# Gate and up products of 12 of 14 chunks as one Strassen step, with the down product in five parts

**Trace summary.** One profiled execution on the slowest core, in us unless ns is written; L12 is line 12 of the kernel. 1 busy time (PEld: TensorE's weight loads), 2 busy tenths in 40 slices (PEclk: granted clock), 3 DMA queues, 4 the chain that ended last, 5 costly groups with the idle time before them and its releaser, 6 DMA issues.

```text
span 744.6 us, 10821 instructions
## 1 busy us (share of the span) xinstructions
PE 718.3 (96%) x4346; PEld 546.2 (73%) x4346; DVE 309.0 (42%) x507; ACT 221.4 (30%) x360; POOL 268.7 (36%) x244
## 2 busy tenths in 40 slices
PE   3999999999999999998999999999999999999998
PEld 1788888888888888875555565567888888888886
DVE  6522211132125576568888857736322111221111
ACT  4421210012110146615656645654112100112100
POOL 5666541045546447610050010203665410356400
PEclk9999999999999999999999999999999999999999
DMA  7121220002212204765674420100212200031011
GB/s 261 44 85 58 72 70 15 1 28 85 71 56 90 92 7 158 168 146 144 149 161 103 112 71 3 45 1 29 85 56 71 71 14 1 6 108 44 1 56 57
DMA packets 19602, 53.93 MB, mean 72 GB/s; under 512 B 2944, under 2 KB 3456, under 8 KB 17920
## 3 DMA queue, kind: packets, MB, share of 16 engines
q1 hardware_dynamic: 19552, 53.23, 24.7%
HBM read 42.48 MB, written 11.14 MB: 72 GB/s over the span
## 4 chain that ended last, share of the span: by engine, by line
PE 90%; DVE 4%; ACT 2%; DMA 1%; issue 1%; POOL 1%; SPq 0%; DVEq 0%; ACTq 0%
PE ps L1075 24%; PE ps L1077 24%; PE ps L1076 24%; PE ps L1314 4%; PE ps L1264 3%; PE ps L1240 2%; ACT probs L738 2%; DVE row_max L982 2%; PE ps L1250 2%; PE ps L1095 1%; PE ps L1327 1%; PE ps L1351 1%; PE ps L1352 1%; PE ps L1358 1%; PE ps L1164 1%
## 5 line engine op out<-in xcount | busy, mean ns | idle before, releaser
L1075 PE MATMUL ps<-xt_hi,gu_hi 128*128 128x512 f32 x448 | 178.5, 398 | 0.2 <-issue 0.2
L1077 PE MATMUL ps<-xt_lo,gu_hi 128*128 128x512 f32 x448 | 176.7, 394 | 0.0
L1076 PE MATMUL ps<-xt_hi,gu_lo 128*128 128x512 f32 x448 | 175.8, 392 | 0.0
L584 POOL TENSOR_TENSOR act_lo<-act_f,act_hi 128x512 fp32r<-128x512 f32 x56 | 72.7, 1298 | 182.6 <-ACT act_hi L686 181.9
L905 DVE TENSOR_TENSOR act_f<-ps,silu_g 128x512 f32<-128x512 f32 x56 | 38.7, 692 | 227.2 <-PE ps L1077 138.5
L676 ACT ACTIVATE silu_g<-ps 128x512 f32<-128x512 f32 x56 | 33.6, 600 | 305.1 <-PE ps L1077 305.1
L1077 PEld LDWEIGHTS ps<-xt_lo,gu_hi 128*128 128x128 f32 x448 | 84.3, 188 | 20.0
L1075 PEld LDWEIGHTS ps<-xt_hi,gu_hi 128*128 128x128 f32 x448 | 84.5, 189 | 19.4 <-issue 1.3
L1076 PEld LDWEIGHTS ps<-xt_hi,gu_lo 128*128 128x128 f32 x448 | 84.4, 188 | 19.2
L738 ACT ACTIVATE probs<-ps 128x1024 f32<-128x1024 f32 x80 | 80.4, 1024 | 56.3 <-PE ps L1250 56.3
L1075 PE MATMUL ps<-wd_hi,act_hi 128*128 128x512 f32 x224 | 88.5, 395 | 0.0
(11 more groups left out here) (105 smaller groups left out, 857.2 us busy)
## 6 DMA issues: line engine op xcount, KB each, us to landing
raw<-w_gu SPq DMA_DIRECT2D x28, 512.0 KB, 3.2
stacks<-staged SPq DMA_DIRECT2D x32, 256.0 KB
ring<-stacks SPq DMA_DIRECT2D x32, 256.0 KB
raw<-w_down SPq DMA_DIRECT2D x28, 256.0 KB, 2.7
ring<-stacks SPq DMA_DIRECT2D x32, 128.0 KB
raw<-w_qkv SPq DMA_DIRECT2D x6, 512.0 KB, 3.3
x<-x_in SPq DMA_DIRECT2D x8, 256.0 KB, 7.7
out<-x SPq DMA_DIRECT2D x8, 256.0 KB, 2.0
```

Of the source, the lines that this page charges most:

```text
L584: nc.gpsimd.tensor_tensor(act_los[f][:, slot_of(c), at], act_fs[f][:, n % 2, :], act_his[f][:, slot_of(c), at].bitcast(F32), ALU.subtract) ...
L1075: nc.tensor.matmul(dst, w[0], v[0], start=first, stop=False)
L1076: nc.tensor.matmul(dst, w[1], v[0], start=False, stop=False)
L1077: return nc.tensor.matmul(dst, w[0], v[1], start=False, stop=last)
```

**Timings so far.**

| what | value |
|---|---|
| median of 3 runs | 746.29 us (746.24 to 747.24) |
| profiled execution: own time, span | 746.41 us, 744.6 us |
| TensorE (PE) matmuls | 718.3 us busy, 96% of the span, 4346 matmuls |
| VectorE (DVE) | 309.0 us busy, 42% |
| ScalarE (ACT) | 221.4 us busy, 30% |
| GpSimd (POOL) | 268.7 us busy, 36% |
| chain of work that ended last | PE 90%, DVE 4%, ACT 2% |
| mean granted clock of TensorE | 1.0 |

**Computes.**

```python
def _L0_ffn_ref(x, ln_w, gate_w, up_w, down_w):
    var = jnp.mean(jnp.square(x), axis=-1, keepdims=True)
    nx = x * jax.lax.rsqrt(var + RMS_EPS) * ln_w
    g = jnp.einsum('bsh,ih->bsi', nx, gate_w)
    u = jnp.einsum('bsh,ih->bsi', nx, up_w)
    return jnp.einsum('bsi,hi->bsh', jax.nn.silu(g) * u, down_w)
x = x + 0.5 * _L0_ffn_ref(_layernorm(x), ...)
x = x + _L0_attn_ref(_layernorm(x), ...)
x = x + 0.5 * _L0_ffn_ref(_layernorm(x), ...)
```

**Patch.** For chunks 2 to 13 the four block products of gate and up (two weight halves along the 512 inputs, two token halves, gate and up) are computed as seven block products of combined weights and combined tokens, each of six matmuls of 128x512: 42 matmuls a chunk where there were 48. Chunks 0 and 1 stay as they were. VectorE makes the token combinations once for each FFN (four sums of high and low, four differences of 128x1024, and four low parts), and for each chunk four combinations of the weights (128x256 each) and the high parts of seven blocks; GpSimd makes the low parts of the seven. Three partial results of a chunk are copied from PSUM by ScalarE and added back by VectorE. The rings of activations and of down weights have four slots instead of eight and seven. The down product runs in five parts, over 3, 3, 3, 3 and 2 chunks; a part starts after the gate and up products of the chunk behind it. The number of its matmuls is the same.

```diff
--- before.py
+++ after.py
-FIRST = 7
+CLASSIC = 2
+PHASES = ((0, 1, 2), (3, 4, 5), (6, 7, 8), (9, 10, 11), (12, 13))
 AHEAD = 2
-SLOTS = FIRST + 1
+SLOTS = 4
 HALVES = B * S // 512
-UNITS = NCH * HALVES
+CU = CLASSIC * HALVES
+ACTS = NCH * HALVES
+MIXED = NCH - CLASSIC
 EPS = 1e-5
...
+LAST = len(PHASES) - 1
+LAST_BANKS = (4, 5, 0, 1, 2, 4, 5, 4)
+MIX_BANKS = ((0, 1, 2), (3, 6, 7))
...
+        t_hi = at(105344, "t_hi", [P, 4, 2, 512], F32R)
+        cg_hi = at(147392, "cg_hi", [P, CLASSIC, 4, 2, P], F32R)
+        gu_hi = [at(163776, "gu_hi0", [P, 7, 2, P], F32R), at(147392, "gu_hi1", [P, 7, 2, P], F32R)]
+        kept = at(186304, "kept", [P, 3, 512], F32)
+        mix = at(192448, "mix", [P, 4, 2, P], F32)
...
+            def mixed_low(f, c):
+                raw_w = raw[:, piece_no["gu", f, c] % RAW, :].rearrange("p (m k n) -> p m k n", m=4, k=2)
+                hi, lo = gu_his[f][c % 2], gu_los[f][c % 2]
+                pool.wait_ge(mixed_hi, mixed_no(f, c) + 1)
+                nc.gpsimd.tensor_tensor(lo[:, 0:2], raw_w[:, 1:3], hi[:, 0:2].bitcast(F32), ALU.subtract)
+                nc.gpsimd.tensor_tensor(lo[:, 3:7], mixes[f][:, :], hi[:, 3:7].bitcast(F32),
+                                        ALU.subtract).then_inc(mixed_lo, 1)
+            def last_low(f, c):
+                raw_w = raw[:, piece_no["gu", f, c] % RAW, :].rearrange("p (m k n) -> p m k n", m=4, k=2)
+                pool.wait_ge(piece_hi, piece_no["gu", f, c] + 1)
+                nc.gpsimd.tensor_tensor(gu_los[f][c % 2][:, 2], raw_w[:, 3], gu_his[f][c % 2][:, 2].bitcast(F32),
+                                        ALU.subtract).then_inc(piece_lo, 1)
             def ffn(f, first):
-                for u in range(first, UNITS):
-                    c, b = UNIT_ORDER[u]
-                    after = ffn_pieces(f)[c] if b == HALVES - 1 else []
-                    for p in after[:1]:
-                        split_low(p)
-                    low(f, u)
-                    for p in after[1:]:
-                        split_low(p)
+                for u in range(first, CU):
+                    low(f, *UNIT_ORDER[u])
+                    if u == 1:
+                        mixed_low(f, 2)
+                        last_low(f, 2)
+                    if u == 2:
+                        split_low(("wd", f, 1))
+                    if u == 3:
+                        split_low(("wd", f, 2))
+                        mixed_low(f, 3)
+                        last_low(f, 3)
+                for c in range(CLASSIC, NCH):
+                    if c > CLASSIC:
+                        low(f, c - 1, 1)
+                        low(f, c - 1, 0)
+                    if 4 <= c + 1 < NCH:
+                        last_low(f, c + 1)
+                    if c + 1 < NCH:
+                        split_low(("wd", f, c + 1))
+                    if c + 2 < NCH:
+                        mixed_low(f, c + 2)
+                low(f, NCH - 1, 1)
+                low(f, NCH - 1, 0)
...
+            def t_high(f, i):
+                act.wait_ge(t_f_ready, 4 * f + i + 1)
+                nc.scalar.activation(t_his[f][:, i], t_fs[f][:, i], ACT.Copy).then_inc(t_hi_ready, 1)
+            def keep(f, c, n, bank, filled, read, kept_now):
+                g = mixed_no(f, c)
+                act.wait_ge(filled, g + 1)
+                if g:
+                    act.wait_ge(read, g)
+                nc.scalar.activation(kepts[f][:, n, :], ps[:, MIX_BANKS[g % 2][bank], :], ACT.Copy).then_inc(kept_now, 1)
+            def mixed_silu(f, c, b, ready, done):
+                act.wait_ge(ready, mixed_no(f, c) + 1)
+                nc.scalar.activation(silu_gs[f][:, b, :], silu_gs[f][:, b, :], ACT.Silu).then_inc(done, 1)
             def ffn(f, first):
-                for u in range(first, UNITS):
+                for u in range(first, CU):
                     if (f, u) != (0, 0):
                         silu(f, u)
+                    if u >= 2:
+                        t_high(f, 2 * u - 4)
+                        t_high(f, 2 * u - 3)
                     if u > first:
-                        high(f, u - 1)
-                high(f, UNITS - 1)
...
+            def token_sum(f, n):
+                k, b = divmod(n, 2)
+                at = (slice(None), slice(2 * k, 2 * k + 2), slice(512 * b, 512 * b + 512))
+                link(nc.vector.tensor_tensor(sums_of[f][n][:, :, :], xt_his[f][at].bitcast(F32), xt_los[f][at].bitcast(F32),
+                                             ALU.add))
+            def token_mix(f, i, x, y, op):
+                last = nc.vector.tensor_tensor(t_fs[f][:, i], x, y, op)
+                last.then_inc(t_f_ready, 1)
+                dve.wait_ge(t_f_ready, 4 * f + i + 1)
+            def token_mixes(f, part):
+                s, t = [s[:, :, :] for s in sums_of[f]], [t_fs[f][:, i] for i in range(4)]
+                if part == 0:
+                    token_sum(f, 1)
+                    token_sum(f, 0)
+                    token_mix(f, 0, s[1], s[0], ALU.subtract)
+                    token_sum(f, 3)
+                    token_mix(f, 1, s[3], t[0], ALU.subtract)
+                else:
+                    token_mix(f, 2, s[3], s[1], ALU.subtract)
+                    token_sum(f, 2)
+                    token_mix(f, 3, s[2], t[1], ALU.subtract)
+            def token_low(f, i):
+                dve.wait_ge(t_hi_ready, 4 * f + i + 1)
+                nc.vector.tensor_tensor(t_los[f][:, i], t_fs[f][:, i], t_his[f][:, i].bitcast(F32),
+                                        ALU.subtract).then_inc(t_ready, 1)
+            def mix_weights(f, c):
+                n = piece_no["gu", f, c]
+                w, s = raw[:, n % RAW, :].rearrange("p (m k n) -> p m k n", m=4, k=2), mixes[f]
+                dve.wait_ge(raw_loaded[n % RAW], 16 * (n // RAW + 1))
+                if mixed_no(f, c):
+                    dve.wait_ge(mixed_lo, mixed_no(f, c))
+                link(nc.vector.tensor_tensor(s[:, 0], w[:, 0], w[:, 3], ALU.add))
+                link(nc.vector.tensor_tensor(s[:, 1], s[:, 0], w[:, 1], ALU.subtract))
+                nc.vector.tensor_tensor(s[:, 2], w[:, 1], w[:, 0], ALU.subtract)
+                link(nc.vector.tensor_tensor(s[:, 3], w[:, 2], s[:, 1], ALU.subtract))
+            def mixed_high(f, c):
+                w = raw[:, piece_no["gu", f, c] % RAW, :].rearrange("p (m k n) -> p m k n", m=4, k=2)
+                if c == 3:
+                    dve.wait_ge(up_done, CU * (f + 1))
+                elif c >= 4:
+                    dve.wait_ge(p167_done, mixed_no(f, c - 2) + 1)
+                nc.vector.tensor_copy(gu_his[f][c % 2][:, 0:2], w[:, 1:3])
+                nc.vector.tensor_copy(gu_his[f][c % 2][:, 3:7], mixes[f][:, :]).then_inc(mixed_hi, 1)
+            def last_high(f, c):
+                w = raw[:, piece_no["gu", f, c] % RAW, :].rearrange("p (m k n) -> p m k n", m=4, k=2)
+                if c >= 4:
+                    dve.wait_ge(p1674_done, mixed_no(f, c - 2) + 1)
+                nc.vector.tensor_copy(gu_his[f][c % 2][:, 2], w[:, 3]).then_inc(piece_hi, 1)
+            def gate_sum(f, c, b, n, filled, kept_now, ready):
+                g = mixed_no(f, c)
+                dve.wait_ge(filled, g + 1)
+                dve.wait_ge(kept_now, g + 1)
+                dve.wait_ge(act_f_ready, ACTS * f + (CU if c == CLASSIC else act_no(c - 1, 0) + 1))
+                nc.vector.tensor_tensor(silu_gs[f][:, b, :], ps[:, MIX_BANKS[g % 2][1 + b], :], kepts[f][:, n, :],
+                                        ALU.add).then_inc(ready, 1)
+            def up_sum(f, c):
+                g, n = mixed_no(f, c), act_no(c, 1)
+                dve.wait_ge(p167_done, g + 1)
+                dve.wait_ge(p5_kept, g + 1)
+                dve.wait_ge(act_ready, ACTS * f + n - 1)
+                nc.vector.tensor_tensor(act_fs[f][:, n % 2, :], ps[:, MIX_BANKS[g % 2][0], :], kepts[f][:, 1, :],
+                                        ALU.add).then_inc(up1_ready, 1)
+            def mixed_gated(f, c):
+                g, n1, n0 = mixed_no(f, c), act_no(c, 1), act_no(c, 0)
+                dve.wait_ge(silu1_done, g + 1)
+                dve.wait_ge(up1_ready, g + 1)
+                nc.vector.tensor_tensor(act_fs[f][:, n1 % 2, :], act_fs[f][:, n1 % 2, :], silu_gs[f][:, 1, :],
+                                        ALU.mult).then_inc(act_f_ready, 1)
+                dve.wait_ge(silu0_done, g + 1)
+                dve.wait_ge(p1674_done, g + 1)
+                dve.wait_ge(act_ready, ACTS * f + n0 - 1)
+                nc.vector.tensor_tensor(act_fs[f][:, n0 % 2, :], ps[:, MIX_BANKS[g % 2][0], :], silu_gs[f][:, 0, :],
+                                        ALU.mult).then_inc(act_f_ready, 1)
             def ffn(f, first):
-                for u in range(first, UNITS):
-                    c, b = UNIT_ORDER[u]
-                    if (c, b) == (SLOTS, 0):
+                for u in range(first, CU):
+                    if u == 3:
```

(174 more changed lines are left out.)

135 lines of the change are left out of this document (92 added, 43 removed).

**Outcome.** The kernel now needs 6.4% more time.

| | before | after |
|---|---|---|
| median | 746.26 us | 794.28 us (793.02 to 794.74) |
| ratio, 95% interval | | 1.0637 (1.0619 to 1.0656) |
| span of the profiled execution | 744.6 us | 792.7 us |
| TensorE busy, matmul records | 718.3 us, 4346 | 709.5 us, 4202 |
| VectorE / ScalarE / GpSimd busy | 309.0 / 221.4 / 268.7 us | 520.9 / 275.1 / 336.3 us |

The account below looks back on a forecast made before the run. The prediction took TensorE to bound the kernel where the change acts. Added 55 us less removed 33 made it 22 us slower, about 768 us; it predicted 766 us, range 738 to 785.

Parts of the forecast that it names:

- sum of the losses, 55 us: Whole kernel: 24 us for chains, 24 for chunks 2 and 3, 5 for the norm, 2 for stores.
- the chain of VectorE and GpSimd in the FFNs: From the end of chunk c to the start of c+2: some 13 us against 9.6; 4 us on each of six groups.
- Removed, 33 us: Gate and up products: 6 matmuls fewer in each of 24 chunks, 144 at 0.229 us, 33 us off the path.
- VectorE and GpSimd exclude each other: Weight combinations and token sums: a VectorE instruction reading two SBUF operands takes 0.75 us alone, 2.54 meeting a GpSimd subtraction.
- Side engines' work for a chunk: Each combined chunk: GpSimd needs about 8.3 us, VectorE 7 to 8, with 9.6 us of matmuls to hide in.
- The queue before chunk 2: VectorE, ahead of the last classic product: twelve token instructions and first combined weights, 17 to 22 us against 11 of matmuls.
- Waits in the FFNs, 48 us forecast: Both FFNs: 24 us from six groups of three chunks, 24 us from chunks 2 and 3.
- The norm behind the short last down part, 5 us forecast: Last down part: 48 matmuls where 168 hid the next stage's norm, 5 us lost.
- Stores bunched at the end, 2 us forecast: End of the kernel: bunched stores add 2 us.
- The favourable case, 733 us if the two engines seldom collide: FFN chain stays near 11 us, only about 20 us lost, 733 us; faster by over 0.2% had chance 0.22.

**Why the prediction was right in direction and wrong in size.**

The main cause of the 48 us: the combinations of tokens and weights keep VectorE busy ahead of what TensorE waits for, and VectorE and GpSimd shut each other out while they make them. Without both combinations, and all else of the change kept, the kernel took 738.7 us, 55.6 us less than with them and 9 us less than the kernel before it. With the combinations kept but one operand of each in PSUM, where they don't shut GpSimd out, it took 760.8 us, 33.5 us less. That run shows what the exclusion costs, with one reserve: some of its instructions also no longer need the result of the one before.

The prediction had the mechanism right: matmuls saved, and more lost to waits for VectorE and GpSimd (the side engines here). The step that failed is its sum of the losses, 55 us, where 81 were found. It had the chain of VectorE and GpSimd in the FFNs too short, since it counted 48 us of waits and priced every matmul beside them at the full clock; and it had the uncovered norm at 5 us, where 13.6 came into the open.

- **Removed, 33 us: right.** 144 matmuls at 0.229 us (two units of 48 took 10.98 us in the timeline before). TensorE's records fell by exactly 144.
- **VectorE and GpSimd exclude each other: right.** It was read from one instruction of the first norm, which took 0.75 us alone and 2.54 us beside a GpSimd subtraction. In the changed kernel the second weight combination took 1.32 us on average, 0.42 with its operand in PSUM. The Trainium skill says ("SBUF — State Buffer", section "Who interferes with whom") that a `tensor_tensor` with both inputs in SBUF contends with GpSimd's reads. The trace agrees. The same section counts casts among the instructions that can run in a mode with both of VectorE's ports. Against such an instruction, by the same section of the Trainium skill, the engine that issues first has the shared ports for its whole instruction, and the other waits. The trace agrees that casts are held up too (a 256-column cast took 0.28 us alone, 0.72 on average); which engine had issued first isn't shown.
- **Side engines' work for a chunk: somewhat more than forecast.** GpSimd was put at 8.3 us (its terms add up to 8.0) and took 9.0 on average in chunks 3 to 13 of the first FFN (two low parts of activations at 1.34, three of gate and up weights at 1.64, 2.43 and 0.80, one of down weights at 1.45). Before the change the two engines were said to be busy for a quarter to a half of the time; in the stretches read it was 56% and 31% for GpSimd, 26% and 19% for VectorE.
- **The queue before chunk 2: nearly right.** Forecast were 17 to 22 us on VectorE before the last product of the unchanged chunks; from the first weight combination to that product it was 20.7 us. But ten of the twelve token instructions stand ahead of it, not all twelve; the exclusion made up for the two.
- **Waits in the FFNs, 48 us forecast: the waits nearly right, the loss too small.** In the second FFN TensorE waited 10.8 us before chunk 2 and 12.1 us in all before later work: 22.9 us, where 24 were forecast. But that FFN lost 30.5 us against its matmuls at the old rate, 8 us more than it waited, and both together 61. After most long gaps the granted clock was 0.50, and the 144 fewer matmuls took only 8.8 us off TensorE's busy time, 24.2 us less than forecast. The forecast had no term for it.
- **What that clock really cost.** Not 24 us. With extra matmuls in the gaps the granted clock stayed at 1.0 in both FFNs and the kernel took 787.4 us, 6.9 us less. Most slow matmuls ran while TensorE would have waited for VectorE and GpSimd in any case. So the waits as read are too short a measure of the side engines' chain: by an estimate (24.2 less 6.9) they would have been some 17 us longer at the full clock. That the forecast of the waits came out nearly right is in part luck: the chain was longer than forecast, and a slow TensorE hid it.
- **The norm behind the short last down part, 5 us forecast: too small.** With only that product cut to two chunks in the kernel before, 13.6 us came into the open. A tile of TensorE's work took 5.25 us with seven chunks and hid VectorE's; with two chunks VectorE sets the pace at 3.65 us a tile, without a pause, and its `y` instruction is held up by GpSimd's subtraction for the projection weights (1.11 us, 0.52 before). The slow clock has no part in it: with it kept at 1.0 by extra matmuls the tiles came no faster.
- **Stores bunched at the end, 2 us forecast: not there.** The last matmul starts 3.6 us before the end in both.
- **The favourable case, 733 us if the two engines seldom collide: wrong as far as was tested.** With the exclusion taken away from the combinations the kernel still took 760.8 us. TensorE still waited 6.8 and 6.2 us before chunk 2 of the two FFNs and 9.0 us for the norm. Casts and the norm's `y` still met GpSimd there, so it isn't the case without any collision.

In sum 55 us of losses were forecast and 81 found: 61 in the two FFNs for 48 (twice the second one's 30.5), 16.6 more in the first FFN, which has the norm at its end, for 5, 3.8 between and in attention for none, and none for the stores' 2. (The forecast gave 766 us, though its terms add up to 768.) The runs split the same 81 us in another way: some 56 to 57 go with the combinations (from 794.3 or, with the kernel before on the same chip as measure, from 796 us to 738.7), 13.6 with the norm, and about 10 are left over that no run took away, short waits for low parts among them.

**What to carry to other kernels.**

Fewer matmuls pay only if the side engines can make the combined operands in the time left; here 33 us of TensorE were bought with 212 us more of VectorE's busy time (309 to 521 us). Of this, what stands before a product that TensorE waits for is the part to add up, in the order of the program. Read each added VectorE instruction's operands: one with two in SBUF, or a cast, can be held up by a GpSimd subtraction beside it (here 0.75 us became 2.54, beside one of 2.37 us). A stage that hid a norm or a transfer must be priced anew when its matmuls shrink, and a forecast with gaps on TensorE needs a term for the clock behind them. That term isn't the surplus of busy time (24 us here): a run with extra matmuls in the gaps shows what the clock costs (6.9 us).

**What the runs showed of the hardware that wasn't expected.**

- The granted clock fell to 0.50 behind much shorter gaps than the long one before chunk 2, and not behind all of them. In the first FFN it fell behind gaps of 3.32 us (chunk 3), 2.53 us (chunk 5) and 2.54 us (chunk 11), but not behind one of 2.54 us (chunk 8); in the second not behind one of 2.62 us (chunk 5). Within these gaps their length alone doesn't decide it.

```profile
68.00:72.00 4.00, 2.60 (x6) 2.11 (x7) 3.90 (x6) 0.00 (x0) 2.76 (x3) 0.68 0.32 80
...
109.00:113.00 4.00, 3.44 (x10) 2.73 (x11) 3.90 (x7) 0.60 (x1) 1.94 (x2) 0.68 0.44 145
...
156.00:160.00 4.00, 1.51 (x7) 0.89 (x5) 2.66 (x4) 0.78 (x2) 4.00 (x5) 1.00 0.00 0
160.00:164.00 4.00, 3.95 (x17) 3.24 (x18) 3.90 (x7) 1.20 (x2) 1.78 (x2) 1.00 0.61 188
```

  The first two windows are the starts of chunks 3 and 5 (0.68 is the mean of a stretch with both levels), the other two are the gap before chunk 8 and what follows it, at the full clock.
- GpSimd loses by the exclusion as well: its 512-column low part of the weights took 1.69 us on average and 2.24 us before chunk 2, where it ran beside the token instructions, and 1.29 us at the least. The combinations are not all of it: with one operand of each in PSUM it still took 1.61 us on average in the first FFN.
- Taking away either combination alone gave nearly half of the loss each (29.8 and 31.4 us), both together 55.6, less than the sum of the two.
